# State pair 0 of the first token half in plain products, x loaded ahead of the weights, and a new order of the last groups and the last chunk

**Profile.** One profiled execution on the slowest core, in us unless ns is written; L12 is line 12 of the kernel. 1 busy time (PEld: TensorE's weight loads), 2 busy tenths in 40 slices (PEclk: granted clock), 3 DMA queues, 4 the chain that ended last, 5 costly groups with the idle time before them and its releaser, 6 DMA issues.

```text
span 1479.2 us, 20035 instructions; the slowest of 8 cores (1466.6 to 1479.2 us)
## 1 busy us (share of the span) xinstructions
PE 1364.6 (92%) x6850; PEld 636.7 (43%) x6850; DVE 855.0 (58%) x1453; ACT 357.6 (24%) x673; POOL 45.2 (3%) x65
## 2 busy tenths in 40 slices
PE   1367899999999999999999999999969999999996
PEld 1233344444444444444444444444424444444442
DVE  2777767546546645655744654665554555555554
ACT  2644322112121221211212122121123233233221
POOL 1101000000000000000000000000000000000000
PEclk9999999999999999999999999999999999999998
DMA  9535457518255463382652232231186144243231
GB/s 205 176 95 134 76 91 107 86 35 111 61 71 72 86 85 59 57 115 35 88 79 56 39 75 43 44 79 36 71 267 221 58 140 137 85 139 108 89 115 57
DMA packets 31586, 139.90 MB, mean 95 GB/s; under 512 B 2784, under 2 KB 17280, under 8 KB 18304
## 3 DMA queue, kind: packets, MB, share of 16 engines
q0 software_dynamic: 7248, 59.94, 26.8%
q1 hardware_dynamic: 23808, 72.39, 14.8%
q10 hardware_dynamic: 432, 6.29, 1.3%
HBM read 174.43 MB, written 36.70 MB: 143 GB/s over the span
## 4 chain that ended last, share of the span: by engine, by line
PE 83%; DMA 7%; DVE 5%; issue 3%; ACT 2%; SPq 0%; POOL 0%; DVEq 0%; ACTq 0%; POOLq 0%
PE ps L374 58%; PE ps L512 15%; PE ps L462 4%; PE ps L491 4%; DMA gs<-og 3%; DMA aop<-wob 2%; DMA aop<-x 2%; DVE stats L669 2%; PE ps L474 1%; ACT aop L535 1%; PE ps L487 0%; DVE aop L683 0%; PE ps L365 0%; DVE wset L710 0%; DVE aop L695 0%
## 5 line engine op out<-in xcount | busy, mean ns | idle before, releaser
L374 PE MATMUL ps<-aop,wset 128*128 128x512 bf16 x4480 | 976.5, 381 | 18.0 <-DVE cu L778 6.9
L374 PEld LDWEIGHTS ps<-aop,wset 128*128 128x128 bf16 x4480 | 438.9, 98 | 551.9 <-issue 31.2
L512 PE MATMUL ps<-aop,wset 128*128 128x512 bf16 x896 | 207.7, 384 | 12.3 <-DMA aop<-wob 9.9
L512 PEld LDWEIGHTS ps<-aop,wset 128*128 128x128 bf16 x896 | 87.2, 99 | 114.8 <-issue 18.9
L590 ACT ACTIVATE cu<-ps 128x512 f32<-128x512 f32 x80 | 47.6, 595 | 358.1 <-PE ps L374 358.0
L773 DVE TENSOR_TENSOR cu<-ps,cu 128x512 f32<-128x512 f32 x80 | 55.1, 689 | 120.3 <-PE ps L374 99.3
L567 ACT ACTIVATE sg<-ps 128x512 bf16<-128x512 f32 x128 | 74.6, 597 | 162.4 <-DVE ps L781 67.0
L781 DVE TENSOR_TENSOR ps<-ps,cu 128x512 f32<-128x512 f32 x80 | 56.0, 700 | 76.5 <-PE ps L374 75.9
L778 DVE TENSOR_TENSOR cu<-ps,cu 128x512 f32<-128x512 f32 x80 | 55.3, 692 | 72.5 <-PE ps L374 72.1
L793 DVE TENSOR_TENSOR ps<-ps,cu 128x512 f32<-128x512 f32 x80 | 55.7, 696 | 55.9 <-PE ps L374 55.9
L801 DVE TENSOR_TENSOR ps<-ps,cu 128x512 f32<-128x512 f32 x80 | 55.7, 696 | 35.8 <-PE ps L374 35.3
(11 more groups left out here) (104 smaller groups left out, 787.5 us busy)
## 6 DMA issues: line engine op xcount, KB each, us to landing
wset<-wp POOLq DMA_DIRECT2D x45, 1024.0 KB, 10.4
aop<-x SPq DMA_DIRECT2D x16, 1024.0 KB, 6.8
wob<-wo POOLq DMA_DIRECT2D x4, 2048.0 KB, 28.4
wset<-x SPq DMA_DIRECT2D x8, 1024.0 KB, 6.9
fh<-x SPq DMA_DIRECT2D x8, 1024.0 KB, 5.3
gs<-og SPq DMA_DIRECT2D x28, 256.0 KB, 3.4
wset<-gs SPq DMA_DIRECT2D x8, 896.0 KB, 8.3
aop<-wob ACTq DMA_DIRECT2D x3, 2048.0 KB, 18.1
```

The source lines that it names most:

```text
L374: ins = e.matmul(out, w_op(m, wop)[:, kk * 128:(kk + 1) * 128], a_op(i, op)[:, kk * H:(kk + 1) * H], start=(kk == 0 and name in ("P1", "P6 ...
L512: ins = e.matmul(ps[n][:], tokens, wo_sb[n][:, k * 512:(k + 1) * 512], start=False, stop=(k == KD - 1), skip_group_check=True)
```

**Timings so far.**

| what | before |
|---|---|
| median of 3 runs (lowest, highest) | 1482.43 us (1481.81, 1538.75) |
| profiled execution: its own time | 1480.84 us |
| its span, slowest core (all cores) | 1479.2 us (1466.6 to 1479.2) |
| PE busy | 1364.6 us (92%) |
| DVE busy, ACT busy | 855.0 us (58%), 357.6 us (24%) |
| group products, 4480 matmuls of 128x512 | 976.5 us |
| wout, 896 matmuls; PE idle ahead of them | 207.7 us; 12.3 us, 9.9 of it on the load of the Wout operands |
| x chunk DMA, issue to landing (median of 16) | 6.8 us |
| weight set DMA, issue to landing (median of 45) | 10.4 us |
| ScalarE table loads put down to L567 | 18, mean 1283 ns |

**Task.**

```python
def layer(x):                                  # x: [8, 2048, 2048] f32
    r = x + attn(layernorm(x))
    return r + ffn(layernorm(r))
def attn(x):
    xn = rmsnorm(x) * rms_w
    ga, gb, zg, z = (xn @ W.T for W in (Wga, Wgb, Wzg, Wz))
    f = sigmoid(xn @ Wf.T + Wf_b)
    z = z * sigmoid(zg)
    h = linear_scan(f.bf16, z.bf16)            # h_t = f_t * h_(t-1) + z_t
    return ((silu(ga) * gb).bf16 * h) @ Wout.T + Wout_b + x
def ffn(h):                                    # 32 experts, rank 16, top 2
    g = softmax(h @ Wr.T) * top2_mask; g = g / (g.sum() + 1e-8)
    out = einsum(g, h @ U, V)
    return out * (0.9 + 0.2 * (g @ sigmoid(attr @ Wa)))
```

**Modification.**

- Half 0 of pair 0 is no longer computed in five Strassen groups but in 20 plain steps, each 16 matmuls of 128x512 into one bank (one projection, one 512-token block b, one state block sc). Blocks b = 0 need only chunks 0 to 3. PE transposes four chunks, then one more chunk after each of the first 12 steps.
- x is loaded through six buffers instead of three, all loads at the head of SyncE's queue; the small constants go through ScalarE's queue; GpSimd holds the first three weight sets back until chunk 2 has landed, and normalizes all 16 chunks (it did the odd ones). ScalarE copies all 16 blocks of an even chunk out of PSUM, and 8 of an odd one; VectorE did 8 of every chunk.
- The sums of the x operands move behind the steps; pairs 1 to 7 run Z and F as (Z,0), (F,0), (Z,1), (F,1). The Wout operands lying in half 0's places are loaded from the end of the third last group on, before from the end of the second last.
- The last chunk's wout goes ahead of the router of chunk 14 and the V product of chunk 13, the remaining products are woven into each other with V results in the free banks 0 to 3, and the last chunk is stored in four parts.

```diff
-GROUPS = [(0, p, i) for i in range(2) for p in range(5)]
-GROUPS += [(j, p, i) for j in range(1, NJ) for p in range(5) for i in range(2)]
+STEPS = [(p, b, sc) for p, b in ((GA, 0), (GB, 0), (ZG, 0), (GA, 1), (GB, 1), (ZG, 1), (Z, 0), (Z, 1), (F, 0), (F, 1))
+         for sc in range(2)]
+NS = len(STEPS)
+GROUPS = [(0, p, 1) for p in range(5)]
+GROUPS += [(j, p, i) for j in range(1, NJ)
+           for p, i in ((GA, 0), (GA, 1), (GB, 0), (GB, 1), (ZG, 0), (ZG, 1), (Z, 0), (F, 0), (Z, 1), (F, 1))]
 NG = len(GROUPS)
...
-SET_OF = [g if g < 10 else 5 + g // 2 for g in range(NG)]
+SET_OF = [5 + g if j == 0 else 5 * j + 5 + p for g, (j, p, i) in enumerate(GROUPS)]
 NSET = SET_OF[-1] + 1
-FIRST = [SET_OF.index(m) for m in range(NSET)]
-LAST = [NG - 1 - SET_OF[::-1].index(m) for m in range(NSET)]
-SUMS_IN = {FIRST[m] - (1 if m <= 10 else 2): m for m in range(1, NSET)}
-EV = 8
-V_BANK = (6, 4, 5, 6)
-def late(g):
-    return (8 + 2 * g, 9 + 2 * g) if g < 4 else (None, None)
+FIRST = {m: SET_OF.index(m) for m in range(5, NSET)}
+LAST = {m: NG - 1 - SET_OF[::-1].index(m) for m in range(5, NSET)}
+SUMS_IN = {FIRST[m] - (1 if m <= 10 or m % 5 == F else 2): m for m in range(6, NSET)}
+def v_bank(c, n):
+    return n if c >= NC - 3 else (6, 4, 5, 6)[n]
+def step_bank(h):
+    return 2 * ((h // 2) % 2) + h % 2
+def base_of(g):
+    return 4 * ((g + 1) % 2)
+def quarter(step):
+    return str(step[1] + 1) + str(step[2] + 1)
...
+def dve_blocks(c):
+    return 8 * (c % 2)
...
         def load_w(m):
-            if m >= 3:
+            if m in (3, 4, 5, 6, 7):
+                e.wait_ge(pe_prod.sem, pe_prod.at("step", m - 3, 1, 1))
+            elif m >= 8:
                 e.wait_ge(pe_prod.sem, pe_prod.at(LAST[m - 3], "P3"))
...
+        def xn_of(c):
+            w = lnp[:, c * 12:(c + 1) * 12]
+            e.wait_ge(x_ld[c % 6].sem, x_ld[c % 6].at(c))
+            e.wait_ge(act_ln.sem, act_ln.at("shift", c))
+            if c >= 3:
+                e.wait_ge(pe_tr.sem, pe_tr.at(c - 3))
+            e.tensor_scalar(xn0[c % 3], xin0[c % 6], w[:, 7:8], w[:, 10:11], ALU.mult, ALU.add
+                            ).then_inc(pool_xn.sem, pool_xn.mark(c))
         e.dma_start(out=idbf[:], in_=id_h[:, :]).then_inc(idbf_ld.sem, idbf_ld.mark("all"))
+        e.wait_ge(x_ld[2].sem, x_ld[2].at(2))
         for m in range(3):
             load_w(m)
-        for c in (1, 3, 5, 7, 9):
-            xn_of(e, c)
+        for c in range(NC):
+            xn_of(c)
         for m in range(3, NSET):
             load_w(m)
-            if m <= 5:
-                xn_of(e, 2 * m + 5)
...
         def load_x(c):
-            if c >= 3:
-                wait_xn(e, c - 3)
-            e.dma_start(out=xin0[c % 3], in_=x_h[c * 128:(c + 1) * 128, :]
-                        ).then_inc(x_ld[c % 3].sem, x_ld[c % 3].mark(c))
-        load_x(0)
-        for dst, src in ((rmsw[:], rmsw_h), (wfb[:], wfb_h), (attrt[:], attrt_h), (wat[:], wat_h)):
-            e.dma_start(out=dst, in_=src[:, :]).then_inc(const_ld.sem, const_ld.mark("all"))
-        for c in range(1, NC):
+            if c >= 6:
+                e.wait_ge(pool_xn.sem, pool_xn.at(c - 6))
+            e.dma_start(out=xin0[c % 6], in_=x_h[c * 128:(c + 1) * 128, :]
+                        ).then_inc(x_ld[c % 6].sem, x_ld[c % 6].mark(c))
+        for c in range(NC):
             load_x(c)
...
         store_out(e, NC - 2)
-        store_out(e, NC - 1)
+        for n in range(4):
+            e.wait_ge(dve_out.sem, dve_out.at(NC - 1, n))
+            e.dma_start(out=out_h[(NC - 1) * 128:NC * 128, n * 512:(n + 1) * 512],
+                        in_=x1[(NC - 1) % 4][:, n * 512:(n + 1) * 512]
...
+        def step(h):
+            p, b, sc = STEPS[h]
+            if b == 0 and sc == 0:
+                e.wait_ge(w_ld[p % 3].sem, w_ld[p % 3].at(p))
+            if h >= 4:
+                free(0, STEPS[h - 4][0], 0, quarter(STEPS[h - 4]))
+            elif h == 0:
+                e.wait_ge(act_aw.sem, act_aw.at("all"))
+            out = ps[step_bank(h)][:]
+            for k in range(KD):
+                ins = e.matmul(out, w_op(p, ((B11, T4), (B21, B22))[k // 8][sc])[:, (k % 8) * 128:(k % 8 + 1) * 128],
+                               a_op(0, ((A11, A12), (S3, A22))[b][k // 8])[:, (k % 8) * H:(k % 8 + 1) * H],
+                               start=(k == 0), stop=(k == KD - 1))
+            ins.then_inc(pe_prod.sem, pe_prod.mark("step", p, b, sc))
...
-        for c in range(8):
+        for c in range(4):
             transpose_x(c)
-        e.wait_ge(act_aw.sem, act_aw.at("all"))
+        for h in range(NS):
+            if h in (0, 6):
+                for c in range(4):
+                    wait_evac(e, 4 * (h // 6) + c)
+            step(h)
+            if 4 + h < NC:
+                transpose_x(4 + h)
...
-                if name == "P5" and a is not None:
-                    bank_free(g - 1, "11")
-                    bank_free(g - 1, "22")
-                    transpose_x(a)
-                if name == "P4" and b is not None:
-                    bank_free(g - 1, "21")
-                    bank_free(g - 1, "12")
-                    transpose_x(b)
...
+        for c in range(NC - 1):
...
             wout(e, c, 3)
+        wout(e, NC - 1, 0)
+        transpose_gu(NC - 3)
+        wout(e, NC - 1, 1)
+        transpose_h2(NC - 2, NC - 4)
+        wout(e, NC - 1, 2)
+        wout(e, NC - 1, 3)
+        scores_and_u(NC - 2, NC - 4)
+        v_of(NC - 3, range(4))
+        transpose_h2(NC - 1, NC - 4)
+        transpose_gu(NC - 2)
+        v_of(NC - 2, range(1))
+        scores_and_u(NC - 1, NC - 4)
+        v_of(NC - 2, range(1, 3))
+        transpose_gu(NC - 1)
+        v_of(NC - 2, range(3, 4))
+        v_of(NC - 1, range(4))
...
+        for dst, src in ((rmsw[:], rmsw_h), (wfb[:], wfb_h), (attrt[:], attrt_h), (wat[:], wat_h)):
+            e.dma_start(out=dst, in_=src[:, :]).then_inc(const_ld.sem, const_ld.mark("all"))
         e.wait_ge(pe_aw.sem, pe_aw.at("all"))
         e.activation(awb[:], ps[0][:, 0:NE], AF.Sigmoid).then_inc(act_aw.sem, act_aw.mark("all"))
...
-        for c in range(8):
+        e.activation(junk[:, 0:1], rmsw[:, 0:1], AF.Exp)
+        for c in range(5):
             scale_of(c)
-            if c % 2 == 0:
-                xn_of(e, c)
             if c >= 1:
                 evac_of(c - 1)
-        evac_of(7)
-        scale_of(8)
-        scale_of(9)
-        xn_of(e, 8)
+        for h in range(NS):
+            if 5 + h < NC:
+                scale_of(5 + h)
+            p, b, sc = STEPS[h]
+            if p in (GA, ZG, F):
+                e.wait_ge(pe_prod.sem, pe_prod.at("step", p, b, sc))
+                gate_of(0, p, 0, quarter(STEPS[h]), ps[step_bank(h)])
+            if 4 + h < NC:
+                evac_of(4 + h)
...
-        for c in range(8):
+        for c in range(5):
             stats_of(c)
-            if c >= 1:
+            if c == 2:
+                e.wait_ge(const_ld.sem, const_ld.at("all"))
+            if c >= 2:
                 evac_of(c - 1)
-            if c == 5:
-                t_sums(0)
-        evac_of(7)
-        s_sums(0)
-        stats_of(8)
-        stats_of(9)
+        for h in range(NS):
+            if 5 + h < NC:
+                stats_of(5 + h)
+            p, b, sc = STEPS[h]
+            if p in (GB, Z):
+                e.wait_ge(pe_prod.sem, pe_prod.at("step", p, b, sc))
+                gate_of(0, p, 0, quarter(STEPS[h]), ps[step_bank(h)])
+            if 4 + h < NC:
+                evac_of(4 + h)
+            if h == 13:
+                s_sums_12(1)
+                s_sums_34(1)
+            if h == 15:
+                t_sums(5)
+                s_sums_12(0)
+        scan(0, 0, 0)
         for g in range(NG):
             j, p, i = GROUPS[g]
...
```

More of the change, by code:

```diff
@@ L160, in fb_of @@
         return fh[:, off:off + H]
-    xin0 = [a_op(1, op).bitcast(F32) for op in (S1, S2, S4)]
+    xin0 = [a_op(i, op).bitcast(F32) for i in range(2) for op in (S1, S2, S4)]
     xn0 = [sg[:, 2048:4096], og[:, 2048:4096], zb[:, 2048:4096]]
@@ L195, in emit_program @@
     wr_ld = signal("wr_ld", 16)
-    x_ld = [signal(f"x_ld{b}", 16) for b in range(3)]
+    x_ld = [signal(f"x_ld{b}", 16) for b in range(6)]
     w_ld = [signal(f"w_ld{s}", 16) for s in range(3)]
@@ L378, in product, with free @@
             ins.then_inc(pe_prod.sem, pe_prod.mark(g, name))
-        def bank_free(g, q):
[L382 to L387, removed]
+        def free(j, p, i, q):
+            if p in (GA, ZG, F):
+                e.wait_ge(act_gate.sem, act_gate.at(j, p, i, q))
+            else:
+                e.wait_ge(dve_gate.sem, dve_gate.at(j, p, i, q))
+        def bank_free(g, q):
+            if g == 1:
+                h = NS - 4 + BANK_OF[q]
+                free(0, STEPS[h][0], 0, quarter(STEPS[h]))
+            elif g >= 2:
+                free(*GROUPS[g - 2], q)
         e.wait_ge(const_ld.sem, const_ld.at("all"))
@@ new lines, in tensor_program, with transpose_gu, v_of @@
```

(193 more changed lines are left out.)

282 lines of the change are left out of this document (81 added, 201 removed).

**Effect.** New time over old: 0.9656, so faster.

| | before | after |
|---|---|---|
| median (lowest, highest) | 1482.39 us (1481.81, 1538.75; 4 runs) | 1431.26 us (1430.86, 1431.68; 4 runs) |
| ratio after / before | | 0.9656, 95% interval 0.9637 to 0.9675 |
| span of the profiled execution, slowest core (all) | 1479.2 us (1466.6 to 1479.2) | 1429.3 us (1421.4 to 1429.3) |
| PE busy | 1364.6 us | 1356.2 us |
| DVE busy, ACT busy | 855.0, 357.6 us | 812.6, 365.8 us |

What follows compares the result with a forecast made beforehand. TensorE was taken to bound the kernel, full from 180 to 1080 us, with the change acting on its three gaps. Sum: 1482 - 27 - 9 - 10 + 1 = 1437 us, expected between 1422 and 1453 us.

Steps and rivals of the forecast that it cites:

- the head: Up to 180 us: TensorE idle falls from 85.6 to about 50 us, 40 extra matmuls cost 9 us; about 27 us saved.
- the passage: Late window before wout: the load holding wout, issued one group earlier, leaves some 3 of 12.3 us idle; about 9 us saved.
- the tail: End of the kernel: last chunk's layer norm under other products, and a last store a quarter as large; about 10 us saved.
- the new order: Groups from 180 to 1080 us: Z and F order loads VectorE near its 12 us, slack absorbs it; 0 to 3 us lost.
- PE's idle time up to 180 us: Start of the kernel: TensorE's idle time falls from 85.6 to about 50 us.
- The first x chunk takes 29.9 us to land: Start of the kernel: first x chunk lands in 29.9 us beside weight loads; alone it should take about 6.8 us.
- The estimate of 40 us for the first step: Start of the kernel: four chunks at about 4 us each and the first weight set let it start near 40 us.
- ScalarE has the longer share of the first twelve steps, 6.1 us each: Twelve steps after the first: ScalarE's copies, gate, scale and table loads take about 6.1 us a step; TensorE idles some 9 us.
- PE's own share of a step: Twelve steps after the first: 16 matmuls of 3.5 us and a transpose of 1.9 us each.
- 10 us more for weight and x arrivals: Up to 180 us: an allowance of 10 us more TensorE idle time for late weights and x.
- its first reason: End of the kernel: the last chunk's layer norm runs under 7 us of router and V products that used to precede it.
- the second reason given: End of the kernel: the last store is a quarter as large; no separate time was given.

**Why the prediction was right, and which of its readings were wrong.**

The prediction was 1437 us (1422 to 1453), as 27 us from the head (all up to 180 us), 9 from the passage to wout and 10 from the tail, less 1 for the new order. The chip gave 1431.26 us. By the traces, on the six cores that can be read without gaps, the gain of the span is 50.5 us on the mean: 30.7 up to the last group product, 8.5 in the passage (5.9 to 11.3) and 11.3 in the tail (9.2 to 11.9). So each term came out within 4 us; but two of the head's readings were wrong, and errors in it offset each other.

**The main cause: the start.** Of the 51.1 us, 29.8 us (mean of the eight cores, 26.7 to 32.9) are there when the last group ends. With the tail alone put back the kernel lost 12.8 us (1444.02 us), with the order of Z and F and the Wout load put back 11.2 us (1442.45 us); 51.1 - 12.8 - 11.2 leaves 27.1 us for the head. That figure is a difference, and holds if the parts add; the head alone was not run. What the trace shows is that the first product starts at 41.8 us instead of 75.5: it needs only the first chunks and no operand sums, and between the next steps there is one short transpose. How much of this is the plain form itself, and how much the six x buffers or the normalization moved to GpSimd, no run separates; the hold on the weights is worth 7.4 us of it.

The 40 more matmuls cost 40 x 0.216 = 8.6 us and are paid out of it. PE's idle time up to 180 us was forecast to fall to about 50 us; it fell from 84.9 to 52.1 us on the mean of the six cores, which less the 8.6 us makes 24.2 us, 3 less than the 27 forecast. The rest was not forecast. Ten of the 16 transposes of x took 1.5 to 1.9 us before and five or six after, the others 1.05, which is an estimated 4 us; and on four cores of the kernel before PE waited once in the groups for VectorE, 1.7 to 3.1 us, and in the changed kernel on none.

**"The first x chunk takes 29.9 us to land": a wrong reading of a row.** The row is a load on the chain, issued at 4.98 us and landed at 34.89 us, and it is the third chunk. The statistics of the kernel before show it (VectorE; start, length):

```profile
16.15 2.47 DVE L669 BATCH_NORM_STATS2 stats<-aop 128x6 f32<-128x512 f32 x4 [16.15 <-DMA wat_s<-wat]
...
25.69 2.47 DVE L669 BATCH_NORM_STATS2 stats<-aop 128x6 f32<-128x512 f32 x4 [6.31 <-DMA aop<-x]
...
34.99 2.47 DVE L669 BATCH_NORM_STATS2 stats<-aop 128x6 f32<-128x512 f32 x4 [4.95 <-DMA aop<-x]
```

The first chunk's statistics waited for the constants until 16.15 us, the second's for x until 25.69, and the third's for x until 34.99. x ahead of the weights alone, in the kernel before, gained nothing (1482.39 against 1482.02 us): it brought the third chunk forward by 8.4 us, but behind three buffers the fourth came no earlier and the fifth 2.9 us later. In the changed kernel, with six buffers, taking the hold away cost 7.4 us.

The estimate of 40 us for the first step came out (41.8 us), but not by the path given, 6.8 us for the first chunk and four chunks at 4 us each. The first chunk's statistics began at 8.68 us; its transpose came at 22.56 us, 6.9 us after the constants at 15.71, and in the kernel before at 23.97 us, so x coming sooner gained 1.4 us there. From the first transpose to the first step it is 19.2 us, 4.8 a chunk.

**"ScalarE has the longer share of the first twelve steps, 6.1 us each": right, and shown.** They took 70.4 us, forecast 73. From the transpose behind the first step to that behind the twelfth it is 64.4 to 64.6 us on every core, 5.9 a step, whether two or three of the steps ran slow. With VectorE taking 8 of the 16 copied blocks of every chunk but the first, the same stretch took 59.6 to 59.9 us and the kernel 1427.27 us, 4.0 us less. ScalarE's timeline in the changed kernel shows what a step costs it:

```profile
70.41 1.28 ACT L624 ACT_TABLE_LOAD   x1
71.71 0.60 ACT L624 ACTIVATE sg<-ps 128x512 bf16<-128x512 f32 x1
72.20 4.24 ACT L598 ACTIVATE aop<-ps,rmsw_s 128x128 bf16<-128x128 bf16 x16
76.46 1.28 ACT L586 ACT_TABLE_LOAD   x1
77.75 0.20 ACT L586 ACTIVATE lnp<-lnp 128x2 f32<-128x2 f32 x1
```

A gate (L624) and a layer-norm scale (L586) each bring a table load of 1.28 us, and an even chunk's 16 copies (L598) take 4.24 us. The Trainium skill, page "ScalarE: Activation LUTs", section "What ACT_TABLE_LOAD costs", gives about 1283 ns for the load and about 1380 ns of drain on top. The trace agrees on the load; no drain shows here, where the load starts 0.02 us after the last copy ends (72.20 + 4.24 = 76.44 and 76.46) and the next activation 0.01 us behind it (77.74 and 77.75).

PE's own share of a step was set too high: its 16 transposes take 1.05 us between full steps, not the 1.9 us read from the idle head of the kernel before. That the idle time of these steps came out as forecast all the same (10.2 us, forecast 9) is luck: some steps ran slow and filled the waits.

**What a wait costs beyond itself: something where nothing else sets the pace, nothing where ScalarE does.** The prediction had no term for matmuls that run slower behind a wait. Within the twelve steps none was needed, as the even 64.4 to 64.6 us show. Behind the wait of 9.16 us at the thirteenth step it was: the eight steps there took 30.27 us, and 27.79 us in the kernel whose wait was gone. The first 13.7 us behind the wait:

```profile
121.30:135.00 13.70, 13.64 (x50) 5.70 (x51) 4.55 (x4) 0.00 (x0) 0.00 (x0) 0.80 0.83 136
```

The granted clock (third number from the end) is 0.80 of full speed on the mean, a stretch that lies partly at 1.2 and partly at 2.4 GHz; from 135.0 us on it is 1.00. The Trainium skill, page "TensorE: Matmul & The Clock Gate", Part 1, says that the clock falls to 1.2 GHz when the engine idles and that matmuls of 512 columns then start every 426.7 ns instead of 215.7; the trace agrees in kind. The same shows behind the waits of the passage, where 14 matmuls of wout took 5.21 us instead of 3.19.

**"10 us more for weight and x arrivals": right in size, and it is one wait.** Of the 20 plain steps of 16 matmuls, the thirteenth waited 9.16 us for the fourth weight set. The set's place had been free since the eighth step; GpSimd issued the load at 110.65 us, behind the normalization of the last chunk in its program. Issued three chunks earlier instead, the wait vanished and the kernel took 1421 us, 10.2 us less. It was the order of one engine's program, not bandwidth.

**The passage: right in size (forecast 9 us; 8.5 us by the traces, 11.2 us when it was put back), wrong in what bounds it now.** The prediction named the last Wout load. In the changed kernel the first wout waits for the bias, 6.6 us on core 4 and 3.1 to 6.6 us on the eight cores, and no wait for Wout shows. The chain that ended last, changed kernel:

```profile
1047.97 0.70 DVE zb L813
...
1048.73 14.81 DMA sg<-woutb
...
1063.85 0.70 ACT ps L606
```

The bias vector is loaded into the place of the gate values of Z, which is free only after the last gate of (Z,1). The new order moved that group from third last to second last, so this load starts a group later, beside the Wout loads, and takes 14.8 us. The move that freed one load delayed another. That a bias load in another place would recover the wait was not tried.

**The new order in the groups: forecast to cost 0 to 3 us, it cost nothing.** From 180 to 1040 us PE is busy 860 of 860 us on six of the cores, and between 220 and 1030 us no wait shows on core 4, one of the two whose records have gaps. With the old order put back the last group product started at 1056.6 us on the mean of the cores, against 1056.2.

**The tail: right (forecast 10 us, 12.8 us when put back), by its first reason and one it did not give.** From the end of the last chunk's wout to the end of the last addition it is 22.4 us (1403.26 to 1425.61) instead of 26.0 (1448.96 to 1474.95), though it now holds 7.3 us of router and V products that used to lie before it: 3.6 + 7.3 = 10.9 us. Some 4 us of it are V products that no longer run slow behind a wait for ScalarE's copy: the last two sets of 16 took 5.86 and 5.31 us before, the last set now 3.63. The store in four parts, the second reason given, brought little: from the last addition to the end of the span it is 4.3 us before (1479.2 - 1474.95) and 3.7 us after (1429.3 - 1425.61).

**What to carry to other kernels.**

Where a matmul engine starves at the start, compare what each form of the product must have before it can begin: a scheme with fewer products but sums over all its input can lose to the plain one for the first part of the work. A slow instruction is worth nothing where the next one waits for another engine anyway: before booking it, look for a core that ran it at full speed, and compare when the next one starts. Ordering loads pays only as far as the buffers allow, and the same hold can be worth nothing in one structure and several microseconds in another. When a group is moved to free one buffer earlier, list every load that waits for something in the moved groups, and look at the program order of each issuing engine before calling a late load a matter of bandwidth.

**What the runs showed of the hardware that was not expected.**

- Sixteen matmuls of 512 columns behind a wait of TensorE took 5.30 or 4.57 us instead of 3.62 on one core, and behind the same wait of 3.62 us another core of the same execution ran them in 3.62. In the twelve steps that ScalarE's copies paced, the stretch was 64.4 to 64.6 us either way. Where nothing else set the pace, a wait of 8.5 us (mean of the cores) brought 2.2 us of slower matmuls.
- A table load of ScalarE stood alone at 1.28 us between two activations, with gaps of 0.02 us before it and 0.01 us behind it.
- Sixteen transposes of 128x128 took 1.86 us between waits in the idle head and 1.05 us between steps of matmuls, there also behind waits of 2.15 and 3.63 us.
